# Graph attention: the tables are made quarter by quarter by VectorE and ScalarE, in one block with the sweeps

**Profiler page.** One profiled execution on the slowest core, in us unless ns is written; L12 is line 12 of the kernel. 1 busy time (PEld: TensorE's weight loads), 2 busy tenths in 40 slices (PEclk: granted clock), 3 DMA queues, 4 the chain that ended last, 5 costly groups with the idle time before them and its releaser, 6 DMA issues. The chain is left out here.

```text
span 1244.8 us, 25046 instructions
## 1 busy us (share of the span) xinstructions
PE 1124.8 (90%) x9291; PEld 729.9 (59%) x9291; DVE 1124.9 (90%) x1533; ACT 849.7 (68%) x1102; POOL 65.9 (5%) x59
## 2 busy tenths in 40 slices
PE   2999999999999998999999554899999999999894
PEld 0344444443444443444443242899998999999894
DVE  6899999998999997999998478899999999999995
ACT  4766665554665663666652055999998999999892
POOL 3940000000000000000000004000000000000000
PEclk9999999999999999999999867899999999999998
DMA  8654554443554543445500006013401520241000
GB/s 269 223 184 141 167 174 143 162 144 120 176 185 139 170 142 130 154 145 161 169 37 2 2 29 277 36 35 131 177 2 53 196 111 19 102 178 61 19 2 18
DMA packets 39174, 148.91 MB, mean 120 GB/s; under 512 B 8820, under 2 KB 13556, under 8 KB 32884
## 3 DMA queue, kind: packets, MB, share of 16 engines
q1 hardware_dynamic: 39032, 147.02, 35.3%
HBM read 111.22 MB, written 35.72 MB: 118 GB/s over the span
## 5 line engine op out<-in xcount | busy, mean ns | idle before, releaser
L1130 PE MATMUL psum<-vals,hmat 128*128 128x165 f16 x4096 | 426.7, 238 | 39.2 <-DVE hmat L1207 25.8
L1130 PEld LDWEIGHTS psum<-vals,hmat 128*128 128x128 f16 x4096 | 317.1, 97 | 45.6 <-issue 35.1
L562 DVE TENSOR_TENSOR acc<-psum,acc 128x1024 f32<-128x1024 f32 x256 | 313.0, 1223 | 22.4 <-PE psum L321 12.4
L321 PE MATMUL psum<-pick,hparts 128*128 128x512 f16 x1024 | 265.5, 382 | 0.8 <-DVE acc L562 0.6
L352 PE MATMUL psum<-rest_pick,hparts 128*128 128x512 f16 x1024 | 251.2, 379 | 4.6 <-DVE acc L571 4.6
L250 ACT CAST code<-psum 128x512 f16<-128x512 f32 x256 | 150.0, 586 | 143.5 <-PE psum L306 143.3
L258 ACT CAST rest_code<-psum 128x512 f16<-128x512 f32 x256 | 151.5, 592 | 124.6 <-PE psum L340 124.6
L1173 ACT ACTIVATE step<-srow,dbig 128x1024 bf16<-128x1024 f32 x196 | 206.1, 1135 | 17.4 <-DVE hmat L1213 11.2
L1173 ACT ACTIVATE step<-wh,dbig 128x1024 bf16<-128x1024 f32 x196 | 205.3, 1135 | 12.7 <-DVE hmat L1213 12.7
L1133 PE MATMUL psum<-plus,mask 128*128 128x132 f16 x1024 | 211.0, 221 | 0.0
L1133 PE MATMUL psum<-acc,mask 128*128 128x132 f16 x1024 | 210.2, 220 | 0.0
(11 more groups left out here) (144 smaller groups left out, 856.9 us busy)
## 6 DMA issues: line engine op xcount, KB each, us to landing
adjs<-in_adj_t SPq DMA_DIRECT2D x128, 512.0 KB, 4.0
mask_t_dram<-mask_t SPq DMA_DIRECT2D x32, 1024.0 KB, 6.5
mask<-mask_t_dram SPq DMA_DIRECT2D x16, 2048.0 KB, 8.0
srow<-s_dram SPq DMA_DIRECT2D x4, 1024.0 KB, 5.5
wh<-s_dram SPq DMA_DIRECT2D x4, 1024.0 KB, 10.6
out_x<-wh SPq DMA_DIRECT2D x4, 512.0 KB, 3.4
last_row<-rest_code SPq DMA_DIRECT2D x64, 1.0 KB, 2.5
xs<-in_x SPq DMA_DIRECT2D x1, 256.0 KB, 3.1
```

Of the source, the lines that this page charges most:

```text
L321: last = nc.tensor.matmul(near_ps[s % 2][:, side * GW:(side + 1) * GW], hparts[:, WIN * window(u) + q, k, :], pick[half][r][:, q % 2, side ...
L562: nc.vector.tensor_tensor(acc_of(u), near_ps[s % 2], acc_of(u), ALU.max).then_inc(maxed, 1)
L1130: nc.tensor.matmul(banks[b][:, k * CH:(k + 1) * CH], m[:, k, b * P:(b + 1) * P], vals[:, c, 2 * a + k, :], start=(c == 0 and k == 0), stop ...
```

**Timings so far.**

- time, median of 3 runs (lowest to highest): 1249.09 us (1247.24 to 1250.73)
- profiled execution: its time, its span: 1246.69 us, 1244.8 us
- busy over the span: PE 1124.8, VectorE 1124.9, ScalarE 849.7, GpSimd 65.9 us
- first VectorE instruction of the tables (L1019): starts at 742.91
- first step on ScalarE (L1173), first matmul of the sweeps (L1130): at 779.64, at 783.34
- one step (L1173), one mask minimum of both heads (L1207): 1.135 us, 1.219 us
- one scalar_tensor_tensor of 1024 columns (L1210): 1.28 us
- PE's granted clock at 764-769, 769-774, 774-779, 779-784, 784-789, 789-794: 0.58, 0.50, 0.50, 0.50, 0.53, 1.00
- DMA at 754-759, 759-764, 764-769, 774-779: 429, 442, 147, 0 GB/s

**Task.**

```python
h = jnp.maximum(_layernorm(x), 0.0)
x = x + L0(h, adj)              # L0: the maximum of h over each row's neighbours, 0 where there are none
h = jnp.maximum(_layernorm(x), 0.0)
Wh = (h @ W).reshape(N, H, D)
s_src = jnp.einsum('nhd,hd->nh', Wh, a_src)
s_dst = jnp.einsum('nhd,hd->nh', Wh, a_dst)
e = s_src[:, None, :] + s_dst[None, :, :]
e = jnp.where(e >= 0, e, ALPHA * e)
e = jnp.where(adj[:, :, None] > 0, e, NEG_INF)
attention = jax.nn.softmax(e, axis=1)
h_prime = jnp.einsum('ijh,jhd->ihd', attention, Wh)
x = x + jax.nn.elu(h_prime.reshape(N, H * D))
```

**Patch.** The two blocks become one. The tables are made quarter by quarter: VectorE makes both products (one instruction multiplies by the exponential and by the constant weight), the weights of all quarters in one instruction each, and clamps the third piece in one instruction, while ScalarE scales and writes it; GpSimd keeps two fills. The order on ScalarE puts the eight source rows between the casts, and TensorE's matmuls of the mean come behind the last source row. The products and the sweeps' buffers share one tile (`work`), so that the first steps wait for the quarter whose place they take, and the second half of the row loads waits for the products and for the mean. Removed lines of the old block, semaphores and the helper `link` (as before) are left out:

```diff
--- before.py
+++ after.py
@@ -906,174 +906,55 @@
             sp.dma_start(srow[a], s_dram[2 * a:2 * a + 2, g * IW:(g + 1) * IW].partition_broadcast(P)).then_inc(srow_in[a], 16)
-        prep = ExitStack()
-        with prep:
...
+        NQ = 4
+        QC = NC // NQ
+        QF = QC * H * C1
+        work = sb("work", [P, (2 * NQ + 1) * QF], F32, scope)
+        bsum = sb("bsum", [P, GB, 2, C1], F32, scope)
+        inv = sb("inv", [P, GB, 2], F32, scope)
+        def quarter_flat(i, q):
+            return work[:, ((1 - i) * NQ + q) * QF:((1 - i) * NQ + q + 1) * QF]
+        def part(i, q):
+            return quarter_flat(i, q).rearrange("p (c h e) -> p c h e", c=QC, h=H)
+        def sweep_buffer(i, q, dt):
+            return quarter_flat(i, q)[:, 0:IW].bitcast(dt).rearrange("p (k i) -> p k i", k=2)
+        def table(n):
+            return work[:, 2 * NQ * QF + n * P:2 * NQ * QF + (n + 1) * P]
+        bexp, dexp, z0 = (table(n).rearrange("p (c h) -> p c h", c=NC) for n in range(3))
+        ones = table(3)
+        exps = (bexp, dexp)
+        step = [sweep_buffer(1, q, BF16) for q in range(3)]
+        hmat = [sweep_buffer(1, 3, F16)] + [sweep_buffer(0, q, F16) for q in range(3)]
+        if NSB == 4:
+            step.append(spare[:, 2 * IW:3 * IW].bitcast(BF16).rearrange("p (k i) -> p k i", k=2))
+        plus = [h2t[:, 0:NC * CD].bitcast(F16).rearrange("p (c k e) -> p c k e", c=NC, k=2),
+                work[:, (2 * NQ - 1) * QF:(2 * NQ + 1) * QF].bitcast(F16).rearrange("p (c k e) -> p c k e", c=NC, k=2)]
+        o = h2t[:, NC * CD:NC * CD + GB * F].rearrange("p (b f) -> p b f", b=GB)
+        neg = spare[:, 3 * IW:3 * IW + GB * F].rearrange("p (b f) -> p b f", b=GB)
+        low = h2t[:, NC * CD + GB * F:NC * CD + GB * F + GB * 2 * C1].rearrange("p (b k e) -> p b k e", b=GB, k=2)
         sums_ps = psum[:].rearrange("p (b e) -> p b e", b=GB)[:, :, 0:2 * CH].rearrange("p b (k e) -> p b k e", k=2)
-        plus1 = sb("plus1", [P, NC, 2, CD], F16, scope)
-        plus = [h2t[:, 0:NC * CD].bitcast(F16).rearrange("p (c k e) -> p c k e", c=NC, k=2), plus1[:]]
-        o = spare[:, 2 * IW:2 * IW + GB * F].rearrange("p (b f) -> p b f", b=GB)
-        neg = spare[:, 2 * IW + GB * F:2 * IW + 2 * GB * F].rearrange("p (b f) -> p b f", b=GB)
-        bsum = sb("bsum", [P, GB, 2, C1], F32, scope)
-        low = sb("low", [P, GB, 2, C1], F32, scope)
-        inv = sb("inv", [P, GB, 2], F32, scope)
+        mean_bank = banks[7][:, 0:F]
...
+        s_rows = h2t[0:H, :]
+        wh_heads = wh[:, :, 0:F].rearrange("p c (h e) -> p c h e", h=H)
+        def quarter(q):
+            return slice(q * QC, (q + 1) * QC)
+        def piece(q, n):
+            return vals[:, quarter(q), :, n * C1:(n + 1) * C1]
         step_ready, hmat_ready, hmat_free, swept = sem("step_ready"), sem("hmat_ready"), sem("hmat_free"), sem("swept")
         plus_ready, summed, elu_ready = sem("plus_ready"), sem("summed"), sem("elu_ready")
@@ -1103,6 +984,14 @@
         with nc.Block() as block:
             @block.sync
             def _(sp):
+                for p in range(NPC):
+                    load(sp, 0, p)
+                sp.wait_ge(s_sb, NG)
+                sp.dma_start(s_dram, s_rows).then_inc(s_out, 16)
+                sp.wait_ge(s_out, 16)
+                rows(sp, 0, 0)
+                sp.wait_ge(full_d, NQ)
+                sp.wait_ge(mean_ps, 1)
                 rows(sp, 0, 1)
                 for g in range(1, NIG):
                     s = NP * g
@@ -1145,9 +1034,25 @@
                                 pe.wait_ge(hmat_ready, made(s, c + k))
                             if c == 0 and k == 0 and s > 0:
                                 pe.wait_ge(summed, PARTS * (s - 1) + TAKEN * (half + 1))
+                            if s == 0 and c == 0 and k == 0 and half == 1:
+                                pe.wait_ge(mean_done, 2)
                             for b in range(half * HALF, (half + 1) * HALF):
                                 block_sums(s, c + k, b)
+                for g in range(NG):
+                    if g >= 4:
+                        pe.wait_ge(s_sb, g - 3)
+                    nc.tensor.matmul(banks[4 + g % 4][0:H, :], w_ext[:, F:F + H], h2t[:, g * GW:(g + 1) * GW],
+                                     start=True, stop=True).then_inc(s_ps, 1)
+                pe.wait_ge(s_sb, NG)
+                pe.wait_ge(ones_ready, 1)
+                pe.wait_ge(clamped, NQ - 1)
+                for c in range(NC):
+                    last = nc.tensor.matmul(mean_bank, ones, wh[:, c, 0:F], start=(c == 0), stop=(c == NC - 1))
+                last.then_inc(mean_ps, 1)
+                pe.wait_ge(low_d_done, NQ)
+                pe.wait_ge(third_done, NQ)
                 for s in range(NSW):
                     if s < NP:
                         pe.wait_ge(plus_ready, s + 1)
@@ -1165,6 +1070,11 @@
                     n = NC * s + c
                     if c == 0:
                         act.wait_ge(srow_in[a], 16 * (g + 1))
+                    if n < 3:
+                        act.wait_ge(low_d_done, n + 1)
+                    elif n < NSB:
+                        act.wait_ge(full_d, NQ)
+                        act.wait_ge(mean_ps, 1)
                     if n >= NSB:
                         before = n - NSB
                         act.wait_ge(hmat_ready, made(before // NC, before % NC))
@@ -1179,15 +1089,119 @@
                     act.wait_ge(neg_ready, g + 1)
                     nc.scalar.activation(neg, neg, ACT.Exp, scale=-1.0).then_inc(neg_exp, 1)
+                for n, t in enumerate(exps):
+                    act.wait_ge(exp_in, n + 1)
+                    nc.scalar.activation(t, t, ACT.Exp).then_inc(exp_out, 1)
+                def source_row(g):
+                    act.wait_ge(s_ps, g + 1)
+                    nc.scalar.copy(s_rows[:, g * GW:(g + 1) * GW], banks[4 + g % 4][0:H, :]).then_inc(s_sb, 1)
+                def high(q):
+                    act.wait_ge(full_b, q + 2)
+                    nc.scalar.copy(piece(q, 0), part(0, q)).then_inc(high_done, 1)
+                def middle(q):
+                    act.wait_ge(second_ready, q + 1)
+                    nc.scalar.copy(piece(q, 1), part(0, q)).then_inc(mid_done, 1)
+                def high_d(q):
+                    act.wait_ge(tables, 3)
+                    act.wait_ge(full_d, q + 1)
+                    nc.scalar.copy(piece(q, NB), part(1, q)).then_inc(d_done, 1)
+                def third_out(q):
+                    act.wait_ge(clamped, q + 1)
+                    nc.scalar.mul(piece(q, 2), part(0, q), THIRD).then_inc(third_done, 1)
+                source_row(0)
+                high(0)
+                source_row(1)
+                for q in range(NQ):
+                    if q < NQ - 1:
+                        high(q + 1)
+                    middle(q)
+                    if q < NQ - 1:
+                        source_row(2 * q + 2)
+                    high_d(q)
+                    if q < NQ - 1:
+                        source_row(2 * q + 3)
+                    third_out(q)
+                act.wait_ge(exp_in, 3)
+                nc.scalar.activation(ratio[:], ratio[:], ACT.Exp).then_inc(exp_out, 1)
                 for s in range(NSW):
                     for c in range(NC):
+                        if s == 0 and c == 2:
+                            act.wait_ge(mean_ps, 1)
+                            nc.scalar.mul(mean[:, :, 0:D], mean_bank.rearrange("p (h e) -> p h e", h=H), TINY / N
+                                          ).then_inc(mean_done, 1)
                         steps(s, c)
                         if c == 16 and s % NP == 0 and s > 0:
                             negative_exp(s // NP - 1)
                 negative_exp(NIG - 1)
+            @block.gpsimd
+            def _(pool):
+                nc.gpsimd.memset(ones, 1.0).then_inc(ones_ready, 1)
+                nc.gpsimd.memset(mean[:, :, D:C1], TINY).then_inc(mean_done, 1)
             @block.vector
             def _(vec):
...
+                dmax = gmax[:, 0:H].unsqueeze(1).to_broadcast([P, NC, H])
+                link(nc.vector.tensor_tensor(bexp, wh[:, :, F + H:E], dmax, ALU.subtract))
+                link(nc.vector.tensor_scalar(dexp, bexp, ALPHA, None, ALU.mult))
+                vec.sem_inc(exp_in, 2)
+                nc.vector.tensor_scalar(ndcol[:], wh[:, :, F + H:E], -1.0, None, ALU.mult).then_inc(tables, 1)
+                nc.vector.tensor_scalar(dbig[:], wh[:, :, F + H:E], BIG, None, ALU.mult).then_inc(tables, 1)
+                link(nc.vector.tensor_tensor(z0, wh[:, :, F:F + H], dmax, ALU.add))
+                nc.vector.tensor_scalar(ratio[:], z0, 0.0, ALPHA - 1.0, ALU.max, ALU.mult).then_inc(exp_in, 1)
+                def weights(i, full, by):
+                    whole = work[:, (1 - i) * NQ * QF:(2 - i) * NQ * QF].rearrange("p (c h e) -> p c h e", c=NC, h=H)
```

(86 more changed lines are left out.)

**Effect.** The kernel needs nearly the same time, 0.22% less.

| | before | after |
|---|---|---|
| time, median of 9 runs (lowest to highest) | 1248.91 us (1244.41 to 1251.08) | 1245.25 us (1243.92 to 1248.72) |
| ratio, 95% interval | | 0.9978 (0.9968 to 0.9989) |
| profiled execution: time, span | 1246.69, 1244.8 us | 1245.92, 1244.4 us |
| last matmul of L306 (first stage) starts at | 651.8 | 655.2 |
| first table instruction | 742.91 | 748.52 |

The ratio makes 2.7 us less (1.4 to 4.0), where 7.5 were forecast; the two medians differ by 3.7, inside that interval. The tables became 5.6 us shorter, and yet the two traces reach the first sweep matmul at the same time, because the execution after arrives at the tables 5.6 us later. The sweeps differ by 0.4.

A forecast was written before the change was run, and what follows sets the result against it. VectorE was taken to bound the 40 us from the first table instruction to the first sweep matmul; 6.0 us from the earlier start and 1.5 from the clock made 7.5 us less, 1241.6 us, range 1238.0 to 1246.0.

The forecast's parts named there:

- The earlier start of the sweeps: Tables up to the first sweep matmul: it would start at about 777.3 instead of 783.34, 6.0 us earlier.
- as counted: VectorE's table work: 20 full passes of about 1.25 us and four clamps of 0.71, 27.8 us, done near 772.
- 30.6 were forecast: Row loads before the sweeps: a load of 5.4 us behind the store, so rows at 773.5.
- the 2.6 that were assumed: Store of the source rows, which end near 765.4: it was put to land at 768.
- The strongest way to the other side: Store again taking 13.3 us: rows near 784, sweep start near 788, time about 1254 us; chance of slower 0.06.
- The full clock at the start of the sweeps: First slow 5 us of the sweeps: beginning at full clock saves up to 2.6 us, counted as 1.5.
- the mean's matmuls to raise the clock: TensorE before the sweeps: matmuls start near 765.4 at clock 0.50, raise it and end by about 776.
- only the start of the sweeps and the clock there can move the end: Whole kernel: sweeps keep their instructions, so only their start and the clock at which they start count.

**Why the prediction had the right side and too large a size.**

**The main cause of the measured outcome.** The tables gave the 5.6 us that the traces show (40.43 to 34.84 from the first table instruction to the first sweep matmul), and 2 to 3 of them were paid back at the other end of the kernel, in lines that the change doesn't touch. With its last multiply taken from GpSimd, the program ends with other code loaded there than its first select needs, and the next execution starts with a wait: that select came at 11.05 us instead of 1.44, and TensorE's first matmul, which needs its result, at 12.47 instead of 7.63. Both directions were run. One useless multiply at the end of the changed kernel put the select back to 1.44, and the time fell to 1243.29 us, a ratio to before of 0.9960 (0.9947 to 0.9973) against 0.9978 (0.9968 to 0.9989) without it, about 2 us. One useless maximum over partitions at the end of the kernel before moved the select to 12.31, and the time rose by 2.9 us by the ratio (1.0023, 1.0012 to 1.0035). The sum is 5.6 and 0.4 from the tables and the sweeps, less 2.9: 3.1 us, where 2.7 (1.4 to 4.0) were measured. Without the late select 6.0 should show, and 5.0 (3.4 to 6.6) were measured.

**The earlier start of the sweeps, put at 6.0 us: right.** It was 5.6 within the stretch. VectorE's subtractions ran at 1.26 us and its clamps at 0.71 throughout, as counted. The rows landed 31.2 us after the first table instruction where 30.6 were forecast: the source rows were ready half a microsecond sooner, but the store took 3.65 us and not the 2.6 that were assumed. The strongest way to the other side, a store as slow as before (13.3 us), did not come about: the mask's transfers were over by then (DMA at 436 GB/s from 764 to 769, at 75 from 769 to 774; the store was issued at 770.46). With GpSimd's part moved to VectorE and nothing else of the change, the stretch took 35.83 us in one trace, so 4.6 of the 5.6 us belong to that one part. In the kernel before GpSimd's multiplies began 9.3 us late, with no recorded cause for the wait, and so ran beside VectorE's cutting: a subtraction took 2.90 us there and 1.25 later, the one-input scaling 2.47 and 0.71. The Trainium skill (GPSIMD Engine Reference, section 1, Specifications) says that GpSimd shares its way to SBUF with VectorE, and that they contend where VectorE reads two inputs from SBUF or runs in a two-port mode; the two-input subtraction agrees, at 2.90 against 1.25. The records show turns rather than a common slowing: VectorE's scaling, begun at 759.71 beside a GpSimd multiply that ran its usual 1.91 us to 761.61, ended at 762.18, 0.57 us behind it, where alone it takes 0.71; at 762.10 VectorE's subtraction was first and took its usual 1.26, and the multiply begun at 762.20 took 2.92.

**The full clock at the start of the sweeps, put at 1.5 us: the term failed.** The prediction expected the mean's matmuls to raise the clock, to end about 1.3 us before the sweeps, and the sweeps to gain from it. They did raise it (granted 0.50 from 769 to 774, 1.00 from 779 to 784), but TensorE then idled for 3.36 us, and the first 5 us of the sweeps had 0.66, a mix of its two levels, where the kernel before had 0.50. The sweeps took 0.4 us less, and even that can't be put down to the clock: with the late select removed and the same 0.66 they took 460.4 us, 0.6 less than the 461.0 of the changed kernel. With TensorE also kept busy by unused matmuls up to the first sweep, and the clock at 1.00 from its start, they took 460.5. ScalarE's steps run without a gap over the first 20 us in both, and what TensorE gains there is lost again by the end. Over all six traces the sweeps took 461.3 and 461.5 us where the clock began at 0.50 and 460.4 to 461.0 where it began at 0.61 to 1.00, so what the clock is worth in them is about 1.1 us at most.

**What the sum left out: the beginning.** This is the step that failed most: the prediction held that only the start of the sweeps and the clock there can move the end, and looked at the stretch that the diff rewrites, so that the rest of the kernel stood at nothing. A row that hinted at it was there: GpSimd sat 9.3 us before its first multiply with nothing that the profile shows to wait for. The prediction took GpSimd's work for something that can be taken away whole; this wait could not, it moved to where nothing hid it, and cost 2 to 3 us. The Trainium skill (GPSIMD Engine Reference, section 2.1, Instruction dispatch) says that new code can be brought into GpSimd at run time and that the first call afterwards waits about 6 us with no instruction in the profile. The traces agree on the wait without a record and show it longer: 7.9 to 11.2 us.

**What of the later arrival at the tables was not the late select.** In the trace of the changed kernel the tables begin 5.6 us later than in the trace before. The late select explains 3.4 of it (the first stage's last code matmul at 655.2 instead of 651.8). The other 2.2 arise behind it: the profiled execution of before took 91.1 us from that matmul to the first table instruction, and the five other profiled executions, with either code loaded last, took 92.8 to 93.3. TensorE's clock goes with it: between 700 and 740 it was 0.74 in the one and 0.65 to 0.70 in the five, and the same sixteen matmuls of the second layer norm took 1.94 us in the one and 3.35 to 3.65 in the five. The one of before was the odd one; its time, 1246.69, was 2.2 us under its median. Why its clock stood higher there no run shows; the agreement of the two traces at the first sweep matmul, 783.34 and 783.36, is in part luck.

**What stays open.** The select's delay of about 10 us costs 2 to 3 at the end. TensorE's first matmul was 4.84 us later and the first gather, the matmul that fetches the picked neighbours, 3.35; which of the buffers and transfers of the first 25 us take up the rest was not tried. Nor does any trace show the loading itself, only the wait.

**What to carry to other kernels.**

Before work is moved off GpSimd, look which code its remaining instructions need, and in what order over a whole execution and on into the next: a wait for code that disappears in one place can come back in front of the first instruction of the next execution, where nothing hides it. Where it does, one tiny instruction of the right kind at the end, for which nobody waits, brings the wait into a stretch in which GpSimd is idle. A difference between two traces in a stretch that the change doesn't touch is to be followed to its first late instruction before it is called chance.

**What the runs showed of the hardware that was not expected.**

- TensorE at a mean clock of 0.66 for the first 5 us of the sweeps took 460.4 us to the end, and 460.5 at 1.00; ScalarE's steps ran without a gap in both.
